# Three buffers for the experts' weights, and experts' outputs by way of device memory

### What does this kernel compute?

```python
# x: [32, 1024, 128] tokens, E = 64 experts, H = 512, K = 8
probs  = softmax(x @ gate_w.T + gate_b, axis=tokens)
topv, topi = top_k(probs, K, axis=tokens)         # each expert picks 8 tokens per image
pooled = sum_k gathered_k * topv_k                # [B, E, 128]
h   = gelu(einsum('ebd,edh->ebh', [pooled, 1], weight1))   # weight1 [64, 129, 512]
out = einsum('ebh,eho->ebo', [h, 1], weight2)              # weight2 [64, 513, 128]
outputs[b, topi] += out * topv                    # scattered back to the tokens
```

### What does the change do?

The weights get three buffers of each kind in place of two. Each group's outputs are written by one transfer of GpSimd's queue to a new tensor `s_oe` in device memory, and VectorE waits for the store of two groups back. `oe_all` is filled from there by four gathers: two (one for each image parity) of the first 56 experts when the stores of groups 0 to 13 have landed, issued behind the store of group 14, and two of the last eight experts behind the last store. Four of the five tiles for `s_wn` are now parts of the second buffers of `w1` and `w2`, and are loaded when group 13 has been computed with them.

```diff
@@ -34,6 +34,7 @@
 E, H, TOPK = 64, 512, 8
 KE = H // 128
 GE = 4
+NW = 3
 Q = 128
 NQ = L // Q
 WINDOW, STRIDE, FIRST = 128, 64, 4
@@ -1507,18 +1508,18 @@
 def expert_weights(nc, st):
 
     w1 = [st.sb("w1_0", [C, GE, H])]
-    w1_loaded = [st.sem(f"w1_loaded{i}") for i in range(2)]
+    w1_loaded = [st.sem(f"w1_loaded{i}") for i in range(NW)]
     return w1, w1_loaded
 
 
 def load_w1(eng, d, w1, w1_loaded, g):
-    eng.dma_start(w1[g % 2][:], d["w1"][g * GE:(g + 1) * GE, 0:C, :].rearrange("e c h -> c e h")
-                  ).then_inc(w1_loaded[g % 2], 16)
+    eng.dma_start(w1[g % NW][:], d["w1"][g * GE:(g + 1) * GE, 0:C, :].rearrange("e c h -> c e h")
+                  ).then_inc(w1_loaded[g % NW], 16)
 
 
 def load_w2(eng, d, w2, w2_loaded, g):
-    eng.dma_start(w2[g % 2][:], d["w2"][g * GE:(g + 1) * GE, 0:H, :].rearrange("e (q j) o -> q e (j o)", j=KE)
-                  ).then_inc(w2_loaded[g % 2], 16)
+    eng.dma_start(w2[g % NW][:], d["w2"][g * GE:(g + 1) * GE, 0:H, :].rearrange("e (q j) o -> q e (j o)", j=KE)
+                  ).then_inc(w2_loaded[g % NW], 16)
 
 
 def experts_and_combine(nc, d, x_sb, pooled, weights, out):
@@ -1529,9 +1530,9 @@
     w1, w1_loaded = weights
     with ExitStack() as ctx:
         st = Store(nc, ctx)
-        w1 = w1 + [st.sb("w1_1", [C, GE, H])]
-        w2 = [st.sb(f"w2_{i}", [128, GE, KE, C]) for i in range(2)]
-        w2_loaded = [st.sem(f"w2_loaded{i}") for i in range(2)]
+        w1 = w1 + [st.sb(f"w1_{i}", [C, GE, H]) for i in range(1, NW)]
+        w2 = [st.sb(f"w2_{i}", [128, GE, KE, C]) for i in range(NW)]
+        w2_loaded = [st.sem(f"w2_loaded{i}") for i in range(NW)]
         ident = st.sb("ident_e", [128, 128])
         pick = [st.sb(f"pick{i}", [E, GE, B]) for i in range(4)]
         b1 = st.sb("b1", [E, H])
@@ -1540,7 +1541,9 @@
         he_t = st.sb("he_t", [128, KE, 128])
         oe = [st.sb(f"oe{i}", [128, C]) for i in range(2)]
         oe_all = st.sb("oe_all", [2 * E, NP, C])
-        wn = [st.sb(f"wn_c{i}", [2 * E, L]) for i in range(NWN)]
+        wn = [st.sb("wn_c", [2 * E, L])]
+        wn += [w1[1][:].rearrange("c e h -> c (e h)")[:, i * L:(i + 1) * L] for i in range(2)]
+        wn += [w2[1][:].rearrange("q e j o -> q (e j o)")[:, i * L:(i + 1) * L] for i in range(2)]
         ps_h = [st.ps(f"ps_eh{i}", [128, H]) for i in range(2)]
         ps_t = st.ps("ps_et", [128, KE, 128])
         ps_o = st.ps("ps_eo", [128, 512])
@@ -1554,29 +1557,37 @@
         het_ready = st.sem("het_ready")
         o_done = st.sem("eo_done")
         oe_ready = st.sem("oe_ready")
-        oe_moved = st.sem("oe_moved")
+        oe_saved = [st.sem(f"oe_saved{i}") for i in range(2)]
+        oe_loaded = st.sem("oe_loaded")
         wn_loaded = [st.sem(f"wn_loaded{i}") for i in range(NWN)]
         mm_done = st.sem("mm_done")
         added = st.sem("added")
         stored = st.sem("stored")
-        MOVES = 2 * GE * 16
+        FIRST_OE = (NGRP - 2) * GE
 
         with nc.Block() as block:
             def load_wn(eng, j):
-                eng.dma_start(wn[j % NWN][:], d["s_wn"][j]).then_inc(wn_loaded[j % NWN], 16)
+                eng.dma_start(wn[j % NWN][:, :], d["s_wn"][j]).then_inc(wn_loaded[j % NWN], 16)
 
             @block.sync
             def _(sp):
                 load_w2(sp, d, w2, w2_loaded, 0)
                 load_w1(sp, d, w1, w1_loaded, 1)
                 load_w2(sp, d, w2, w2_loaded, 1)
-                for g in range(2, NGRP):
-                    sp.wait_ge(h_done, g - 1)
+                load_w1(sp, d, w1, w1_loaded, 2)
+                load_w2(sp, d, w2, w2_loaded, 2)
+                for g in range(NW, NGRP):
+                    sp.wait_ge(h_done, g - NW + 1)
                     load_w1(sp, d, w1, w1_loaded, g)
-                    sp.wait_ge(o_done, g - 1)
+                    sp.wait_ge(o_done, g - NW + 1)
                     load_w2(sp, d, w2, w2_loaded, g)
-                for j in range(NWN):
-                    load_wn(sp, j)
+                load_wn(sp, 0)
+                sp.wait_ge(h_done, NGRP - 2)
+                load_wn(sp, 1)
+                load_wn(sp, 2)
+                sp.wait_ge(o_done, NGRP - 2)
+                load_wn(sp, 3)
+                load_wn(sp, 4)
                 for b in range(B):
                     sp.wait_ge(added, b * 2 + 2)
                     sp.dma_start(out[b], x_sb[:, b, :]).then_inc(stored, 16)
@@ -1585,7 +1596,7 @@
 
             def pe_first(pe, g):
 
-                pe.wait_ge(w1_loaded[g % 2], 16 * (g // 2) + 16)
+                pe.wait_ge(w1_loaded[g % NW], 16 * (g // NW) + 16)
                 pe.wait_ge(pick_ready, g + 1)
                 if g >= 2:
                     pe.wait_ge(he_ready, g - 1)
@@ -1593,7 +1604,7 @@
                 nc.tensor.matmul(bank[:], pick[g % 4][:].rearrange("e a b -> e (a b)"), b1[:], start=True, stop=False,
                                  skip_group_check=True)
                 for c in range(GE):
-                    last = nc.tensor.matmul(bank[32 * c:32 * c + 32, :], pooled[:, g * GE + c, :], w1[g % 2][:, c, :],
+                    last = nc.tensor.matmul(bank[32 * c:32 * c + 32, :], pooled[:, g * GE + c, :], w1[g % NW][:, c, :],
                                             start=False, stop=True, skip_group_check=True)
                 last.then_inc(h_done, 1)
 
@@ -1607,7 +1618,7 @@
                 last.then_inc(t_done, 1)
 
             def pe_second(pe, g):
-                pe.wait_ge(w2_loaded[g % 2], 16 * (g // 2) + 16)
+                pe.wait_ge(w2_loaded[g % NW], 16 * (g // NW) + 16)
                 if g:
                     pe.wait_ge(oe_ready, g)
                 nc.tensor.matmul(ps_o[:, 0:C], pick[g % 4][:].rearrange("e a b -> e (a b)"), b2[:], start=True, stop=False,
@@ -1616,7 +1627,7 @@
                 for j in range(KE):
                     for c in range(GE):
                         last = nc.tensor.matmul(ps_o[32 * c:32 * c + 32, 0:C], he_t[:, j, 32 * c:32 * c + 32],
-                                                w2[g % 2][:, c, j, :], start=False, stop=(j == KE - 1),
+                                                w2[g % NW][:, c, j, :], start=False, stop=(j == KE - 1),
                                                 skip_group_check=True)
                 last.then_inc(o_done, 1)
 
@@ -1629,7 +1640,7 @@
                     if g + 1 < NGRP:
                         pe_first(pe, g + 1)
                     pe_second(pe, g)
-                pe.wait_ge(oe_moved, MOVES * NGRP)
+                pe.wait_ge(oe_loaded, 64)
                 for j in range(NP):
                     pe.wait_ge(wn_loaded[j % NWN], 16 * (j // NWN) + 16)
                     for q in range(2):
@@ -1640,16 +1651,16 @@
                             nc.tensor.matmul(ps_c[n % 4][:], oe_all[E * q:E * q + E, j, :],
                                              wn[j % NWN][E * q:E * q + E, h * 512:(h + 1) * 512]).then_inc(mm_done, 1)
 
-            def pool_move(pool, g):
+            def pool_save(pool, g):
 
                 pool.wait_ge(oe_ready, g + 1)
-                if g:
-                    pool.wait_ge(oe_moved, MOVES * g)
-                for c in range(GE):
-                    for q in range(2):
-                        e = g * GE + c
-                        pool.dma_start(oe_all[E * q + e:E * q + e + 1, :, :],
-                                       oe[g % 2][32 * c + q:32 * c + 32:2, :]).then_inc(oe_moved, 16)
+                pool.dma_start(d["s_oe"][g], oe[g % 2][:]).then_inc(oe_saved[g % 2], 16)
+
+            def pool_gather(pool, e0, e1):
+
+                rows = d["s_oe"].rearrange("g (c n q) o -> q (g c) n o", c=GE, q=2)
+                for q in range(2):
+                    pool.dma_start(oe_all[E * q + e0:E * q + e1, :, :], rows[q, e0:e1]).then_inc(oe_loaded, 16)
 
             @block.gpsimd
             def _(pool):
@@ -1662,7 +1673,14 @@
                         nc.gpsimd.tensor_copy(pick[(g + 2) % 4][:], ident[0:E, (g + 2) * GE:(g + 3) * GE].unsqueeze(2)
                                               .to_broadcast([E, GE, B])).then_inc(pick_ready, 1)
                     if g >= 0:
-                        pool_move(pool, g)
+                        pool_save(pool, g)
+                    if g == NGRP - 2:
+                        for i in range(2):
+                            pool.wait_ge(oe_saved[i], 16 * (NGRP // 2 - 1))
+                        pool_gather(pool, 0, FIRST_OE)
+                for i in range(2):
+                    pool.wait_ge(oe_saved[i], 16 * (NGRP // 2))
+                pool_gather(pool, FIRST_OE, E)
 
 
             def act_gelu(act, g):
@@ -1694,7 +1712,7 @@
             def dve_oe(dve, g):
                 dve.wait_ge(o_done, g + 1)
                 if g >= 2:
-                    dve.wait_ge(oe_moved, MOVES * (g - 1))
+                    dve.wait_ge(oe_saved[g % 2], 16 * (g // 2))
                 nc.vector.tensor_copy(oe[g % 2][:], ps_o[:, 0:C]).then_inc(oe_ready, 1)
 
             @block.vector
```

(1 more changed line is left out.)

### What does the profiler show before the change?

The page is one execution under the profiler, slowest core; times in us unless marked ns, Lnnn a source line. Parts: engine busy times, 40 slices in busy tenths (PEclk is TensorE's granted clock), DMA queues, the critical chain, the costliest instruction groups (busy, mean ns, idle before and its releaser), DMA issues. The chain is left out here.

```text
span 2952.5 us, 152479 instructions
## 1 busy us (share of the span) xinstructions
PE 2759.5 (93%) x64289; PEld 2504.6 (85%) x64289; DVE 1760.2 (60%) x9991; ACT 2032.8 (69%) x6705; POOL 799.0 (27%) x1364
## 2 busy tenths in 40 slices
PE   1999999999999999999999999997999999898675
PEld 0999999999999999999999999995888888788332
DVE  7455555555555555555555555557777787886115
ACT  6777777777777777777777777775788877444000
POOL 3222222222222222222222222222112221332341
PEclk9999999999999999999999999998999999998667
DMA  7000000000000000000000000001111110111777
GB/s 272 4 5 5 5 5 5 5 5 5 5 5 5 5 5 5 5 4 5 5 5 5 5 5 5 5 5 46 37 37 37 37 37 11 44 44 44 265 228 308
DMA packets 62605, 115.77 MB, mean 39 GB/s; under 512 B 23744, under 2 KB 28544, under 8 KB 61792
## 3 DMA queue, kind: packets, MB, share of 16 engines
q1 hardware_dynamic: 52864, 90.18, 8.8%
q0 software_dynamic: 6400, 9.45, 0.9%
q10 hardware_dynamic: 2656, 6.40, 0.6%
HBM read 79.24 MB, written 25.30 MB: 35 GB/s over the span
## 5 line engine op out<-in xcount | busy, mean ns | idle before, releaser
L502 DVE CUSTOM_DVE_ANT_1 h_parts<-ps_ta,h_parts 128x64 f16<-128x64 f32 x1024 | 229.4, 224 | 655.7 <-ACT ps_ta L422 654.2
L420 ACT ACTIVATE h_parts<-ps_ha,z_undo 128x64 f16<-128x64 f32 x1024 | 318.6, 311 | 317.5 <-PE ps_ha L342 280.9
L342 PE MATMUL ps_ha<-h_parts,w_hi 128*128 128x32 f16 x8192 | 519.5, 177 | 0.1
L342 PE MATMUL ps_hb<-h_parts,w_lo 128*128 128x32 f16 x8192 | 514.8, 176 | 0.0
L342 PE MATMUL ps_ha<-h_parts,w_lo 128*128 128x32 f16 x8192 | 514.7, 176 | 0.0
L342 PE MATMUL ps_hb<-h_parts,w_hi 128*128 128x32 f16 x8192 | 514.6, 176 | 0.0
L342 PEld LDWEIGHTS ps_ha<-h_parts,w_hi 128*128 128x128 f16 x8192 | 394.8, 96 | 62.4 <-issue 52.3
L342 PE MATMUL ps_ha<-h_parts,w_hi_s 128*128 128x32 f16 x8192 | 368.7, 176 | 0.0
L342 PE MATMUL ps_hb<-h_parts,w_hi_s 128*128 128x32 f16 x8192 | 359.6, 176 | 0.0
L342 PEld LDWEIGHTS ps_ha<-h_parts,w_lo 128*128 128x128 f16 x8192 | 349.4, 96 | 0.0
L342 PEld LDWEIGHTS ps_hb<-h_parts,w_hi 128*128 128x128 f16 x8192 | 349.4, 96 | 0.0
(11 more groups left out here) (281 smaller groups left out, 7903.7 us busy)
## 6 DMA issues: line engine op xcount, KB each, us to landing
w<-in_w SPq DMA_DIRECT2D x32, 1024.0 KB, 7.8
r_b<-s_ln SPq DMA_DIRECT2D x32, 512.0 KB, 3.6
out_y<-x_sb SPq DMA_DIRECT2D x32, 512.0 KB, 14.8
x_sb<-in_x SPq DMA_DIRECT2D x7, 2048.0 KB, 24.2
s_wn<-wn POOLq DMA_DIRECT2D x16, 512.0 KB, 3.0
sm<-rows SPq DMA_DIRECT2D x384, 1.0 KB, 2.1
wn_c<-s_wn ACTq DMA_DIRECT2D x11, 512.0 KB, 8.9
wn_c<-s_wn SPq DMA_DIRECT2D x5, 512.0 KB, 8.9
```

The costliest lines, as they stand in the source:

```text
L342: ins = nc.tensor.matmul(ps_h[half][i][:, p, m % 2, s // 2, :], w[:, k, m * 128:(m + 1) * 128], hx[q][:, k, r, :], start=False, stop=last, ...
L420: nc.scalar.activation(h_hi[p][:, 2 * half:2 * half + 2, s, :], z, ACT.Tanh, scale=z_undo[:, 0:1]).then_inc(hi_ready[half], 1)
L502: nc.vector.tensor_tensor_reduce(h_lo[p][:, 2 * half:2 * half + 2, s, :], h[half][:], h_hi[p][:, 2 * half:2 * half + 2, s, :], H_SCALE, -3 ...
```

### What were the times without the change?

| | us |
|---|---|
| median of 3 runs | 2946.9 (2944.3 to 2947.08) |
| the profiled execution, its time | 2954.35 |
| the profiled execution, its span in the trace | 2952.5 |
| granted clock over the span | 0.97 |
| GpSimd busy in the span | 799.0 |
| moves `oe_all<-oe`: issues, median time to landing | 128, 5.1 |
| loads of the experts' weights, median time to landing | 7.8 |

### What was predicted before the run?

The prediction took weight traffic and PE together to bound the experts' stage once the chain of moves was gone, at 7.0 us a group. 30 - 2 = 28 us gained gave 2919 us, between 2907 and 2930.

### Did it help?

The edit saved 1.2% of the run time.

The changed kernel takes 2908.87 us (median of 4, 2907.15 to 2913.23) against 2946.81 us for the kernel before beside it: a ratio of 0.9876, 95% interval 0.9863 to 0.9889, so 38 us or 1.2% faster.

A forecast was written before the change was run, and what follows sets the result against it.

The forecast's parts named there:

- the early stretch was limited by weights and the later one by moves: Experts' stage, old kernel: first weights limit at 7.5 us a group, later the chain of small moves, close to 9.8 us.
- The two terms that it gave for the chain: Experts' stage, small moves: 3.02 us of issue and 5.85 us of landing, close to 9.8 us a group.
- a group would take 7.0 us: Experts' stage after the change: weight traffic and PE together bound it; 16 groups from 2738 end at 2850 us.
- TensorE's need as 6 us or more: Experts' stage: PE worked some 6 us a group at clock 0.76 and may need more at 0.6 to 0.7.
- 1 to 2 us would be lost behind the last outputs: Before the combine: store then gather, perhaps 12 us with issue, against some 10 us for the old last moves.
- the way to a slower time: First gather clogs the queue before the last store; over 36 us would end near 2955 us; slower had chance 0.03.
- the combine would keep its length: Combine: bound by DMA, 0.91 busy over 62 us, and moves the same bytes after the change.
- the late tiles: Combine: four of five tiles fetched ahead come later than before, which may cost a microsecond.
- The sum: Whole kernel: about 30 us gained in the groups less 2 us lost behind them, 28 us gained, giving 2919 us.

### Why was the prediction right in direction and low in size?

**The cause.** The stage of the experts was held by two limits close to each other, and the change lifts both. The first was GpSimd's cycle: eight issues of 0.48 us, the 0.3 us copy of the `pick` tile with which TensorE adds the biases of a later group, and 5.5 to 5.8 us of idleness until the moves had landed, 9.7 us a group. The second was the round trip of the weights with two buffers, 7.7 us a group. Lifting the first alone gained 10 to 12 us (2936.3 us with one store per group and two buffers, 2936.9 us with the old moves and only their wait left out, against 2948.5 us). Lifting the second alone, third buffers with the old moves, gained nothing: 2956.1 us, 8 us slower, and why it is slower is open. Lifting both gained 38 us (2908.9 us), and 37 us with all 128 old moves in place, their wait left out and three buffers (2910.9 us); so the way through device memory is not needed for the gain. What is left is the loads of the weights, 5.5 us a group: with `w2` loaded for three groups only, the changed kernel took 2890.6 us.

**That the early stretch was limited by weights and the later one by moves.** Right in what held TensorE. With the moves replaced and two buffers kept, two groups took 15.4 us, 7.7 us each, near the 7.5 us a group that the prediction read from the old kernel's early stretch; and there TensorE was idle for 4.1 us until a load of weights had landed. But the moves were no faster early on: in the old trace their sets were issued at 2751.03 and, four groups on, at 2785.82 us, 8.7 us a group, and with three buffers and the old moves GpSimd's cycle was 9.5 us from the start. The weights had their turn only as long as the `pick` tiles copied ahead lasted: at 2781.49 us TensorE began a group 0.1 us behind its copy, where the three groups before had found theirs 2 us or more old. This link from the moves to TensorE, the copy behind them in GpSimd's order, the prediction did not name; the old trace had it, with matmuls that began 0.1 us after that copy. The two terms that it gave for the chain, 3.02 and 5.85 us, add up to 8.9 us and not to 9.8; the sets they belong to stand 9.7 us apart.

**That a group would take 7.0 us.** This is the step that was mis-sized. Measured from the first `pick` copy to the last outputs, the 16 groups took 90.8 us, 5.7 us each; the prediction had 112 us. Two parts of it failed. It scaled the early 7.5 us a group by the DMA share of 0.86 to 6.4 us, as if 293 GB/s at that share were 341 GB/s when full; the engines moved 390 GB/s at a share of 1.05, and a group took 5.5 us. The share is no scale for the rate across different mixes of transfers: with three buffers and the old moves among the loads, their wait left out, the engines showed nearly the same share, 1.06, and moved 347 GB/s. And it took TensorE's need as 6 us or more, from stretches at a granted clock of 0.58 to 0.76. That clock went with the waits. In the kernel with one store per group and two buffers the eight matmuls into `ps_eh` took 1.86 us after a wait of 3.8 us for weights, the 1.2 GHz level; in the changed kernel they took mostly 1.00 us, the 2.4 GHz level, and the granted clock was 0.91 over 2760 to 2800 us. Where TensorE never waited, in the changed kernel with `w2` loaded for three groups only, the granted clock was 1.00 and a group took 4.15 us. The Trainium skill, page "TensorE: Matmul & The Clock Gate", section "HAM oscillation — how this bites in real kernels", describes this pattern, in which a wait for DMA between short bursts makes each burst start cold; this case's trace agrees, with the 1.86 and 1.00 us above.

**That 1 to 2 us would be lost behind the last outputs.** Right: 12.7 us from the last copy into `oe` to the combine, where it had been 10.7 us. A store that landed in 7.7 us, more than the 5.85 us that the prediction allowed for a landing, and a gather that landed in 3.4 us make up most of it. The last store was issued 0.3 us behind the last copy into `oe`, after the first gathers, and landed beside them; the way to a slower time that the prediction named, the first gathers clogging the queue for over 36 us, did not come: they landed 6.6 and 8.6 us behind their issue.

**That the combine would keep its length.** Right: 62.3 and 62.0 us, so the late tiles cost nothing that shows. That DMA is what bounds it was not tested.

**The sum.** Predicted 30 - 2 = 28 us, a time of 2919 us. The traces show 46 us from one combine's start to the other (2890.28 - 2844.15): 51 us of it from the groups, less 2 us at the end, less 2.9 us by which the stage began later in the changed kernel's trace. The medians show 38 us, as the profiled execution of the kernel before was a long one; part of that is in the same stage, which took 152.5 and 146.3 us in two traces. The time lies 10 us below the predicted one and near the lower end of the range. That it lies inside is in part luck: the groups gained 51 us where the prediction had 30, and two things took back about half of that miss: the trace it was read from was a slow one, 7.5 us over the median, and the stage began later in the changed kernel's trace.

### What carries over to other kernels?

When a stage runs at the pace of one limit, look for the next one before pricing its removal: here one half of the change was worth 10 to 12 us, the other nothing, and both together 38 us. Read an engine's need per step from a stretch in which it does not wait, since a clock that has fallen during waits makes the engine look like a limit that goes away with the waits. A wait for landing between independent transfers can be most of what many small transfers cost; counting completions by buffer lifts it, and what stands behind the wait in the same engine's order (here a 0.3 us copy) is freed with it. The transfers themselves were not free here: with all 128 among loads at full rate the groups took 101.2 us and not 90.8 us.

### What did the runs show of the hardware?

- The last of eight small moves, of 16 pieces of 512 bytes each, landed 1.65 us after its issue when no load was in flight (the last three sets of eight in the old trace) and mostly 5.4 to 6.0 us after it beside loads of weights. The Trainium skill, page "DMA: Bandwidth & Descriptors", section "Anatomy of one DMA — SWDGE (gpsimd) path", gives a fixed part of about 2.0 us; the quiet landings are near it, the loaded ones mostly some three times that.
- The DMA engines, nearly all of their bytes loads of weights from device memory, held 389 to 391 GB/s in three stretches of 20 us, with one core running. The Trainium skill, page "DMA: Bandwidth & Descriptors", section "Where 436 GB/s comes from", says that for transfers between device memory and on-chip memory the side of device memory binds, at about 358 GB/s, which it works out as half of what two cores share; here, with one core, the measurement is higher, and it decides.
- A gather of 56 experts by 16 pieces (448 KB) took GpSimd at most 0.94 us to issue, a move of 16 pieces (8 KB) 0.48 us: at most twice the time for 56 times the pieces.
